# Routed experts of a decoder layer: every expert on every token, against tokens grouped by expert into 31 tiles of 128 slots

**Profile.** How to read it: one execution, slowest core, us unless ns; L and a number is a source line. 1 busy time by engine, 2 the same in 40 slices (tenths; PEclk the granted TensorE clock), 3 DMA queues, 4 the chain that set the end, 5 groups by cost and what they waited for, 6 DMA issues and landing times.

```text
span 922.6 us, 13496 instructions
## 1 busy us (share of the span) xinstructions
PE 893.3 (97%) x4816; PEld 546.0 (59%) x4816; DVE 521.0 (56%) x1047; ACT 485.9 (53%) x646; POOL 322.3 (35%) x163
## 2 busy tenths in 40 slices
PE   6999999999999999999999999999999999999997
PEld 3676544454554554554455445444877778777776
DVE  3455446766666776676676666556454444444444
ACT  3335565667666676666667666665143333333332
POOL 0500037632557533476343353346012121121210
PEclk9999799999999999999999999999999999999999
DMA  9220000000000000000000000000111111111111
GB/s 291 97 92 1 1 20 5 1 1 1 20 1 1 1 1 1 20 1 1 1 1 1 1 2 1 1 1 1 40 40 57 44 40 60 40 52 47 40 40 45
DMA packets 8884, 25.74 MB, mean 28 GB/s; under 512 B 1440, under 2 KB 1952, under 8 KB 8736
## 3 DMA queue, kind: packets, MB, share of 16 engines
q1 hardware_dynamic: 8832, 25.06, 8.2%
HBM read 23.87 MB, written 1.05 MB: 27 GB/s over the span
## 4 chain that ended last, share of the span: by engine, by line
PE 89%; DVE 4%; issue 3%; ACT 2%; DMA 1%; SPq 0%; DVEq 0%; ACTq 0%
PE ps L471 20%; PE ps L734 15%; PE ps L450 15%; PE ps L510 10%; PE ps L758 8%; PE ps L484 4%; PE ps L702 3%; DVE big L1233 2%; PE ps L746 2%; PE ps L615 2%; PE ps L428 2%; PE ps L524 2%; ACT big L864 1%; PE ps L569 1%; PE ps L624 1%
## 5 line engine op out<-in xcount | busy, mean ns | idle before, releaser
L864 ACT ACTIVATE big<-ps 128x1024 f32<-128x1024 f32 (+1 forms) x208 | 212.0, 1023 | 98.6 <-PE ps L450 83.6
L471 PE MATMUL ps<-big,kvn 128*64 128x512 f32 (+1 forms) x832 | 203.0, 606 | 0.0
L1134 POOL TENSOR_TENSOR big<-big 128x1024 f32<-128x1024 f32 x64 | 157.5, 2461 | 101.6 <-ACT big L864 101.4
L450 PE MATMUL ps<-arr 64*128 64x512 f32 (+1 forms) x1248 | 170.4, 398 | 0.9 <-ACT Bo_sb L957 0.9
L1256 DVE TENSOR_TENSOR big<-big 128x1024 f32<-128x1024 f32 (+1 forms) x80 | 115.7, 1447 | 60.9 <-ACT big L864 60.8
L877 ACT ACTIVATE big<-ps 128x836 f32<-128x836 f32 x128 | 110.8, 866 | 71.3 <-PE ps L510 70.6
L510 PEld LDWEIGHTS ps<-arr 64*128 64x128 f32 x512 | 67.2, 186 | 137.2 <-issue 49.9
L510 PE MATMUL ps<-arr 64*128 64x418 f32 x512 | 135.9, 436 | 11.4 <-DVE mxs L1233 7.5
L734 PE MATMUL ps<-arr 128*128 128x512 f32 x600 | 146.1, 392 | 0.3 <-issue 0.2
L450 PEld LDWEIGHTS ps<-arr 64*128 64x128 f32 (+1 forms) x1248 | 111.3, 181 | 32.4 <-issue 6.5
L1233 DVE CUSTOM_DVE_ANT_0 big<-ps,big,mxs 128x418 f32<-128x418 f32 x128 | 78.4, 650 | 80.5 <-PE ps L510 80.5
(11 more groups left out here) (146 smaller groups left out, 817.3 us busy)
## 6 DMA issues: line engine op xcount, KB each, us to landing
big<-in_ffw SPq DMA_DIRECT2D x25, 448.0 KB, 3.2
big<-in_wq SPq DMA_DIRECT2D x4, 512.0 KB, 14.5
big<-in_wo SPq DMA_DIRECT2D x4, 512.0 KB, 5.6
kraw<-in_ctxk SPq DMA_DIRECT2D x4, 416.0 KB, 3.3
big<-in_wkcq SPq DMA_DIRECT2D x4, 384.0 KB, 13.7
x_sb<-in_x SPq DMA_DIRECT2D x2, 512.0 KB, 7.3
arr<-mrow SPq DMA_DIRECT2D x64, 2.0 KB
out<-x_sb SPq DMA_DIRECT2D x4, 256.0 KB, 2.2
```

The source lines that it names most:

```text
L450: last = mm(ps[0:m, bank + half, :], w[rows, b % 2, at], q[rows, g % 3, :], start=kt < 2 and w is dhi and q is qhi, stop=kt >= 2 and q is ...
L471: last = mm(ps[64 * r:64 * r + 64, 4, :], kvn[0:m, (g // UNITS) % 2, kt, 0, :], probs[0:m, n % 4, r * 512:r * 512 + 512], start=kt == 0, s ...
L864: acts(probs[0:m, n % 4, :].rearrange("p (h q) -> p h q", h=2), ps[0:m, bank:bank + 2, :], ACT.Exp).then_inc(s_exp, 1)
L1134: nc.gpsimd.tensor_tensor(accP, accP, probs[:, n % 4, :], ALU.add).then_inc(s_addP, 1)
```

**Starting point.**

- time, median of 3 runs: 927.76 us (923.64 to 933.13)
- the profiled execution: 924.38 us, span 922.6 us
- mean granted TensorE clock: 0.992
- PE busy: 893.3 us (97%)
- DVE busy: 521.0 us (56%)
- ACT busy: 485.9 us (53%)
- POOL busy: 322.3 us (35%)
- share of the chain that ended last: PE 89%, DVE 4%, issue 3%, ACT 2%, DMA 1%

**Computes.**

```python
# T = 1024 tokens, H = 256, I = 176, E = 16 experts, K = 2 choices, SI = 352
x = hidden_states.reshape(-1, H)
scores = jax.nn.softmax(jnp.einsum('th,eh->te', x, gate_w), axis=-1)
topk_w, topk_idx = jax.lax.top_k(scores, K)
combine = jnp.sum(jax.nn.one_hot(topk_idx, E, dtype=x.dtype) * topk_w[..., None], axis=1)
gu = jnp.einsum('th,ehj->etj', x, w_gate_up)
h = _swiglu(gu, I)                      # silu(first half) * second half
y = jnp.einsum('eti,eih,te->th', h, w_down, combine)
y = y + _swiglu(x @ shared_gate_up, SI) @ shared_down
# around it: x = x + ffn(_layernorm(x))
```

**Modification.** The combine matrix is gone. From the two choices of each token the kernel computes a slot: matmuls with a triangular matrix and a matrix of ones count the tokens of each expert ahead of this one, every expert's group begins at a multiple of 128, and 31 tiles of 128 slots are enough for any routing. GpSimd scatters the normalised tokens to their slots in a DRAM tensor `xs` (16 indirect DMAs of 128 rows), which was filled with zeros during cross-attention. Then each of the 31 tiles is loaded, transposed, taken through one expert's gate, up and down weights, and stored to `ys`. The expert is read for each tile into a register of TensorE from `owner`. These matmuls are plain float32, without high and low parts. All 16 experts' weights lie in SBUF, loaded during and right after cross-attention. When all tiles are stored, GpSimd gathers two rows for every token (16 indirect DMAs), and VectorE adds them, weighted, to x. Chunks 0 and 1 of the shared expert stay where they were; chunk 2 follows the last tile. Loops on the engines become unrolled code.

```diff
 SHARED = 2 * I
...
 NS = -(-SHARED // P)
 assert NS == 3
-NF = NS + NE
-FW = 2 * KD * P + D + P
+FW = 2 * KD * P + D
+IK = I // 2
+EW = 2 * KD * I + 2 * D
+CHOICES = 2
+TILES = (CHOICES * T + E * (P - 1)) // P
+STEPS = T // P
+RING = 4
...
-CROW = 32
-CROWS = CROW + E
...
-        big = sb("big", [P, 25088])
+        big = sb("big", [P, 24064])
+        ones64 = sb("ones64", [P, 64])
+        idx = sb("idx", [P, CHOICES * TT], u32)
+        owner = sb("owner", [1, TILES], i32)
...
-        nctx = big[:, 15360:15872]
-        est = big[:, 15872:16384]
+        idle = xn[:, :, :, :].rearrange("p h t d -> p (h t d)")
+        est, nctx, corr = idle[:, 512:1024], idle[:, 1024:1536], idle[:, 1536:2048]
+        zeros = big[:, 17732:17732 + D]
         above = (part(16896, 16896 + NW, a=2), part(15360, 15360 + NW, a=2))
...
+        members = cf[:, 784:800]
+        parts = cf[:, 800:816]
+        base = cf[:, 816:832]
+        through = cf[:, 832:848]
+        slots = cf[:, 848:864].rearrange("p (c t) -> p c t", c=CHOICES)
+        ranked = cells(cf, 864, 864 + TILES, 1)
+
+        WAT = 4608
+        W = part(WAT, WAT + E * EW, a=E)
+        xg = part(0, RING * D, a=RING)
+        yo = part(1024, 1024 + RING * D, a=RING)
+        xT = big[:, 2048:2560].rearrange("p (s k n) -> p s k n", s=2, k=KD)
+        gated = part(2560, 2560 + 2 * I, a=2)
+        hid = part(2912, 2912 + 2 * I, a=2)
+        hidT = big[0:IK, 3264:3776].rearrange("p (s k n) -> p s k n", s=2, k=2)
+        yg = part(WAT, WAT + CHOICES * TT * D, a=CHOICES * TT)
+        xs = nc.dram_tensor("xs", (TILES * P, D), f32).ap()
+        ys = nc.dram_tensor("ys", (TILES * P, D), f32).ap()
 
         ps = es.enter_context(nc.psum_tensor("ps", [P, 8, 512], f32))
...
-            sp.wait_ge(s_const, 2)
+            sp.wait_ge(s_const, 3)
+
+            def load_expert(e):
+                sp.dma_start(W[:, e, :], experts[e]).then_inc(ld_w, 16)
+
             for g in range(-1, G - 1):
                 if g >= 0 and g % UNITS == 0 and g // UNITS + 1 < B:
 
@@ -385,8 +443,20 @@
                 if n:
                     sp.wait_ge(s_sc, KT * (n - 1) + 2)
                 if n == 1:
-                    load("rank", rank[:, :, :], consts[:, P:2 * P].rearrange("p (t e) -> p t e", t=TT))
-                    load("gate", gate_sb[:, :], gate)
+                    sp.wait_ge(s_zero, 1)
+                    sp.dma_start(xs.rearrange("(i p) d -> p i d", p=P),
+                                 zeros.rearrange("p (o d) -> p o d", o=1).broadcast_to([P, TILES, D])).then_inc(s_zeroed, 16)
+                if 2 <= n < 7:
+                    load_expert(9 + n)
+                if n == G - 4:
+                    sp.wait_ge(s_kraw, B)
+                    load("late", lc, lateconsts)
+                    load("gate", gate_sb, gate)
+                    sp.dma_start(wraw[2], ffw[2]).then_inc(ld_ffw[2], 16)
+                if n == G - 1:
+                    sp.wait_ge(s_qp, G)
+                    for c in range(2):
+                        sp.dma_start(wraw[c], ffw[c]).then_inc(ld_ffw[c], 16)
                 for half in range(2):
...
             sp.wait_ge(s_pv, KT * G)
-            sp.wait_ge(s_acc, G)
-
-            def load_chunk(c, slot, recycled=True):
-                if recycled:
-                    sp.wait_ge(s_whi, c - 1)
-                    sp.wait_ge(s_wlo, c - 1)
-                sp.dma_start(wring[:, slot, :], ffw[bass.ds(c, 1)].rearrange("o p n -> p (o n)")).then_inc(ld_ffw[slot], 16)
-
-            load_chunk(0, 0, False)
-            load_chunk(1, 1, False)
-            with sp.Fori(0, PAIRS + 1) as i:
-                for slot in range(2):
-                    load_chunk(i * 2 + 2 + slot, slot)
-            load_chunk(NF - 1, 0)
+            sp.wait_ge(s_sum, G)
+            sp.wait_ge(s_zeroed, 16)
+            sp.wait_ge(s_mrd, 2 * ROUNDS * G)
+            for e in range(3, 11):
+                load_expert(e)
+            sp.wait_ge(s_o2, 4)
+            for e in range(3):
+                load_expert(e)
+
+            def load_tokens(i):
+                if i >= RING:
+                    sp.wait_ge(s_xt, i - RING + 1)
+                sp.dma_start(xg[:, i % RING, :], xs[i * P:(i + 1) * P, :]).then_inc(ld_xg[i % RING], 16)
+
+            def store_rows(i):
+                sp.wait_ge(s_yc, i + 1)
+                sp.dma_start(ys[i * P:(i + 1) * P, :], yo[:, i % RING, :]).then_inc(st_y[i % RING], 16)
+
+            sp.wait_ge(s_xs, 16 * CHOICES * TT)
+            for i in range(RING):
+                load_tokens(i)
+            for i in range(TILES):
+                if i + RING < TILES:
+                    load_tokens(i + RING)
+                store_rows(i)
             for i in range(4):
-                sp.wait_ge(s_fin, i + 1)
+                sp.wait_ge(s_fin, 2 * i + 2)
                 sp.dma_start(out[:, 2 * i:2 * i + 2, :], x_sb[:, 2 * i:2 * i + 2, :]).then_inc(s_out, 16)
             sp.wait_ge(s_out, 64)
 
...
 
-            def combine_rows(n, slot, half, first=False):
-
-                if not first:
-                    pe.wait_ge(s_hc, n - 1 - N0)
-                mm(ps[:, 6 + half, :], whi[0:CROWS, slot, FW - P:FW], cT[:, half * 512:half * 512 + 512],
-                   start=True, stop=True).then_inc(s_c, 1)
-
...
@@ -798,38 +873,84 @@
             product(1, 1, 1, 7)
             down(2, 1, 0, 0)
 
-            def half_chunks(c, slot, first=False):
-
-                for half in range(2):
-                    n = c * 2 + half
-                    if half == 0:
-                        pe.wait_ge(s_whi, c + 1)
-                        pe.wait_ge(s_wlo, c + 1)
-                    gate_up(n, slot, half)
-                    combine_rows(n, slot, half, first=first)
-                    down(n - 1, slot if half else 1 - slot, 1 - half, 1 - half)
+            arrived(pe, "late")
+            pe.wait_ge(s_taken, 1)
+            pe.wait_ge(s_hu, 3)
+            both = rt[:, 5].rearrange("p t e -> p (t e)")
+            mm(ps[:, 5, 0:TT * E], above_diag, both, start=True, stop=False, skip_group_check=True)
+            for t in range(1, TT):
+                mm(ps[:, 5, t * E:TT * E], ones, both[:, 0:(TT - t) * E], start=False, stop=t == TT - 1, skip_group_check=True)
+            mm(ps[:, 5, TT * E:2 * TT * E], ones, both, start=False, stop=True, skip_group_check=True).then_inc(s_count, 1)
+            down(3, 1, 1, 1)
+
+            def tokens_up(i):
+
+                pe.wait_ge(ld_xg[i % RING], 16 * (i // RING + 1))
+                if i < 2:
+                    pe.wait_ge(s_x3, 2)
+                else:
+                    pe.wait_ge(s_xc, i - 1)
+                for k in range(KD):
+                    last = nc.tensor.transpose(ps[:, i % 2, k * P:(k + 1) * P], xg[:, i % RING, k * P:(k + 1) * P], ident[:, :])
+                last.then_inc(s_xt, 1)
+
+            def hidden_up(i):
+
+                pe.wait_ge(s_h, i + 1)
+                if i < 2:
+                    pe.wait_ge(s_silu, NH - 2)
+                    pe.wait_ge(s_hu, NH - 2)
+                else:
+                    pe.wait_ge(s_htc, i - 1)
+                for k in range(2):
+                    last = nc.tensor.transpose(ps[0:IK, 4 + i % 2, k * P:(k + 1) * P], hid[:, i % 2, k * IK:(k + 1) * IK],
+                                               ident[:, :])
+                last.then_inc(s_ht, 1)
+
+            def expert_gate_up(i, expert):
+                if i == 0:
+                    pe.wait_ge(ld_w, 16 * E)
+                pe.wait_ge(s_xc, i + 1)
+                if i < 2:
+                    pe.wait_ge(s_x3, 4)
+                else:
+                    pe.wait_ge(s_h, i - 1)
+                for k in range(KD):
+                    w = W[:, bass.ds(expert, 1), k * 2 * I:(k + 1) * 2 * I].rearrange("p o n -> p (o n)")
+                    last = mm(ps[:, 2 + i % 2, 0:2 * I], xT[:, i % 2, k, :], w, start=k == 0, stop=k == KD - 1)
+                last.then_inc(s_gu, 1)
+
+            def expert_down(i, expert):
+                pe.wait_ge(s_htc, i + 1)
+                if i >= 2:
+                    pe.wait_ge(s_yc, i - 1)
+                for k in range(2):
+                    w = W[0:IK, bass.ds(expert, 1), KD * 2 * I + k * D:KD * 2 * I + (k + 1) * D]
+                    last = mm(ps[:, 6 + i % 2, 0:D], hidT[:, i % 2, k, :], w.rearrange("p o n -> p (o n)"), start=k == 0, stop=k == 1)
+                last.then_inc(s_yd, 1)
+
+            pe.wait_ge(s_owner, 1)
+            of_tile = {}
+            for i in range(TILES + 2):
+                if i < TILES:
+                    of_tile[i] = pe.value_load(owner[0:1, i:i + 1], min_val=0, max_val=E - 1)
+                    tokens_up(i)
+                if i >= 2:
+                    hidden_up(i - 2)
+                if 1 <= i <= TILES:
+                    expert_gate_up(i - 1, of_tile[i - 1])
+                if i >= 2:
+                    expert_down(i - 2, of_tile[i - 2])
 
             pe.wait_ge(s_whi, 3)
```

(287 more changed lines are left out.)

106 lines of the change are left out of this document (56 added, 50 removed).

**Forecast.** TensorE alone bounded the old kernel's end; in its place a serial chain: slots about 703 us, tiles from 728 to 821, store 3, gathers 21, landing and output 5, span near 850; predicted 852 us, range 828 to 892.

**After the run.** The edit saved 7.6% of the run time.

The changed kernel takes 858.35 us (median of 4 runs, 852.52 to 860.39) against 926.57 us before: a ratio of 0.9244, 95% interval 0.9175 to 0.9314. In a second set of runs it took 853.48 us, ratio 0.9182 (0.9144 to 0.9221).

A forecast was written before the change was run, and what follows sets the result against it.

The forecast's parts named there:

- 1.3 us on each indirect DMA: Scatters and gathers: each indirect DMA estimated at 1.3 us, so 21 us for 16 at either end.
- a landing time of 2.2 us: Scatters and gathers: upper bound per indirect DMA if each waited for its landing, 35 us for 16.
- The chunk under the gathers: Tail: the shared expert's last chunk, four products of 1.4 us and two down projections of 1.6 us, hides under the gathers.
- The step that failed: Start of the sum: the second choice is known near 696.5 us, with no delay counted ahead of it.
- The term that was too large: Tile loop: 2.5 us of TensorE work, taken as 2.9 us with register reads and handoffs; 90 us for 31 tiles.
- the forecast 93: Tile loop to the last rows copied: 90 us for 31 tiles and 3 us to drain.
- The feared clock: Tile loop: TensorE, idle during the scatter, then gets half its clock through the tiles, 78 us more.
- The strongest case against: Tiles and indirect DMAs: half clock (78 us) plus waits for landing (29 us), about 959 us; slower by over 1% had 0.04.
- The other half of that case: Scatters and gathers: each indirect DMA waits for its landing, 29 us more.

**Why the prediction was right, and where two of its steps were not.**

**The cause of the gain.** Before the change every token went through the hidden rows of all 16 experts: 44 half-chunks of 4.79 us, 211 us, in which TensorE did nothing else and bounded the kernel. Grouped by expert the same sums need 31 tiles, and a tile costs 2.49 us of TensorE: 77 us. With 15 of the tiles left out, the stretch of the tiles was 37.8 us shorter, 2.52 us a tile, and neither the gap before it nor the tail behind it grew. The arithmetic itself did not become cheaper: a float32 matmul of 256 columns takes 0.44 us (14.01 us for 32), the three float32r matmuls that it replaces took 0.41 us (1.62 us for 12). The gain is the number of tokens each expert sees: 31 x 128 = 3968 slots in place of 16 x 1024 = 16384 pairs of token and expert. That is a quarter, while 77 us are more than a third of 211 us. 14 us of the 77 are the four transposes of each tile (0.44 us a tile), which the routed chunks of the kernel before did not need.

**Where two thirds of it went.** 211 us were removed and 64 us gained (922.6 to 858.2 us between the profiled spans). From the router's second choice to the end the kernel before took 226 us (696.3 to 922.6 us), the 211 among them, and the changed one takes 146 us: 8 until the slots are ready, 82 in the tile loop, and two waits on GpSimd with everything in series, which are 26.5 us from the slots to the first tile, all of which TensorE is idle, and 29.6 us from the last tile's rows to the end. Another 16 us are lost ahead of the second choice (below). Each indirect DMA of 128 rows holds GpSimd for 1.27 us (0.96 us and 0.30 us until the next). With half of the 32 left out, the gap was 12.1 us and the tail 10.3 us shorter. Some 2 us of the gap were a pause before the fifteenth scatter: with 3072 bytes a partition for GpSimd's descriptors in place of 2048 it was gone, and the gap was 24.7 us in place of 26.7. The prediction put 1.3 us on each indirect DMA, below a landing time of 2.2 us, and that held; no row had shown a price, so that it fell so close to 1.27 us is in part luck.

**The chunk under the gathers.** The prediction took the shared expert's last chunk, which follows the last tile, to be hidden under the gathers. It is: TensorE and VectorE are done with it at 839 us, the gathers run until 851.9 us. Put into the wait for the scatters instead, it left the time from the slots to the end within 0.5 us (137.7 and 138.2 us).

**The step that failed: cross-attention taken as untouched.** The sum started from the second choice of each token, the router's last step, being known at 696.5 us, as in the trace before. It was known at 712.4 us, and at 707.0 us in a second profiled execution of the same kernel. The change also fills 4 MB with zeros during cross-attention, and the prediction did not price where that transfer stands. It is issued right ahead of four 2 KB transfers on the same queue, which carry the maxima of the scores of the second of cross-attention's 16 units. The first of these took 7.27 us to issue, TensorE waited 7.7 us for them, and its matmuls then ran at half the granted clock for 13 us, until 176.9 us (eight records took 3.61 us, later 1.94 us). Together that unit lost 12.5 us in the profiled execution and 9.3 us in another. With the fill issued behind the four transfers, the unit took 33.4 us, as before the change, and the kernel 847.07 us (844.2 to 849.7), against 853.48 and 858.35 us in two sets of runs of the change as it is. The fill moved the same bytes there, so the place in the queue did it, not the traffic. The Trainium skill says ("DMA: Bandwidth & Descriptors", Queues, rings and completion order) that the transfers of one issuing engine share its row of rings and that each DMA engine consumes descriptors in ring order; the two traces agree. The other 3.6 us of the late start are 2.0 at the first unit, where half the granted clock is recorded for 10.2 to 20.5 us, differently from execution to execution and for 13.7 us before the change, and 1.6 at the last unit, where eight matmul records take 2.61 us in place of 1.94 and a stretch of 3.4 us at half the granted clock is recorded in every kernel with the change. What lowers it there was not settled: the trace before has the same two short idle times of TensorE (0.70 and 0.96 us) at that place, and the full clock.

**The term that was too large: 2.9 us for a tile.** The sum of columns gave 2.5 us, and 0.4 us was added for register reads and handoffs. The measured period is 2.49 us. The register is read in 0.49 us (31 TENSOR_LOAD of `owner`), but no matmul waits for it, and in the whole loop TensorE waits for other engines for 1.2 us, 0.6 while the pipeline fills and 0.6 while it drains. The Trainium skill ("DMA: Bandwidth & Descriptors", Latency and other measured facts) puts the least time of a `tensor_load` at about 600 ns; these were below that, 486 ns at the median, and the measurement decides. The loop of 81.9 us is 11 us under the forecast 93.

The two misses, 16 us late and 11 us quick, largely cancelled. So 852 us forecast and 858.35 us measured agree better than the steps do, and that closeness is luck.

**The feared clock.** The strongest case against was half the clock through all tiles. The granted clock did fall to half while TensorE stood idle for the scatters; it was back at full at 750.4 us, 3.7 us into the tiles. The first tile was slow (four gate and up records in 2.58 us, 1.35 us in a later tile). The next tile's were back at 1.41 us. The whole loop took 4.7 us more than 31 periods of 2.49 us (81.9 and 77.2 us), with the filling and draining of the pipeline in it, so the low clock cost less than that and not 78 us. The other half of that case, each indirect DMA waiting for its landing, did not come about either: they start 1.27 us apart.

**What to carry to other kernels.**

When a change adds a large transfer "in the background", look at what stands behind it on the same queue at that moment: a 2 KB transfer behind 4 MB is as late as the 4 MB, and issuing the large one behind the small ones, a move of one block of the program, gave back 9 to 12.5 us in that unit. When work on all tokens is turned into work on routed ones, count the compute by its tiles, but price the scatter and the gather as serial blocks at both ends. Judge a variant by stretches between fixed points of the trace as well as by its total: two of the runs here differed by 7 us in total for a reason that lay ahead of all edited code.

**What was not expected of the hardware.**

- An indirect DMA of 128 rows of 1 KB costs GpSimd 1.27 us, scatter or gather; with 2048 bytes a partition for descriptors the fifteenth scatter in a row waits 1.8 us more, with 3072 none of 16 does. No gather waits so, though 16 of them follow each other with the same 2048 bytes.
- The granted clock as recorded and the matmuls' own durations agree within a microsecond. In cross-attention half is recorded from 159.9 to 176.9 us: eight matmul records take 3.61 us from 166.8 us, 2.67 us from 175.3 us (the end of the half clock lies within them) and 1.94 us from 180.9 us. At the first tiles half is recorded until 750.4 us, and four gate and up records take 2.58 us from 748.0 us and 1.41 us from 751.7 us.
- How long the half clock lasts differs between executions of the same code. Around an idle time of 7.7 us in cross-attention it was recorded for 17.1 us in two profiled executions and for 10.2 us in four; TensorE had been working again for 13 us in the two, and for 5 to 6 us in the four, when the full clock came back. With no idle time there, the fill being issued behind the small transfers, it did not fall.
